# Transposing DMAs of the FFN norm issued from ScalarE's queue, with a reordered passage between the two FFNs and a last block in two halves

### What does this kernel compute?

```
# attention part: xn = ln1(x); k, v, r from mixes of xn and its shift by one token
x = x + r * wkv @ Wo
yn = _ln(x, ln2_g, ln2_b)
yp = _shift(yn)
kk = jnp.square(jax.nn.relu((0.5 * yn + 0.5 * yp) @ Wfk))
rr = jax.nn.sigmoid(yn @ Wfr)
attn = x + rr * (kk @ Wfv)
# layer
x = _layernorm(x + attn)                     # norm between
h = (x - mu) * rsqrt(var + EPS) * ln_gamma + ln_beta   # FFN norm
z = silu(h @ w1 + fc1_bias) @ w2 + fc2_bias
x = _layernorm(x + (x + 0.5 * z))            # last norm
```

### What was edited?

For all blocks, `turn_c`, the transposing DMA of the FFN norm, moves from SyncE's queue to ScalarE's, where it stands between the reciprocal roots of the tiles. VectorE writes the normalized tiles at other places: z1 after tile 2's sums, z2 and z3 after tile 3's. The gain and bias are applied to all 512 tokens at once instead of 384 and then 128, with 2 chunks on ScalarE and 6 on VectorE instead of 3 and 5, and `up` takes the chunks in the order in which they are written. From attention block 3 on, four receptance groups stand in the passage instead of three, the last k and v groups take accumulator banks 0 and 3, and the receptance groups the banks in another order.

In the last block the first 8 groups of `up` run in two halves of 256 tokens: the first half needs the transposes of tiles 0 and 1 only, and its gain and bias come before tile 3's sums. The last norm of that block takes its reciprocal root on ScalarE by logarithm and exponential.

```diff
@@ plan_of, b >= 3
-                 r=[48] * 3 + [64 + 2 * (c - 3) for c in range(3, 8)],
-                 t=[64, 64] + [65 + 2 * (c - 3) if c > 3 else 65 for c in range(2, 8)])
+                 r=[48] * 4 + [67, 69, 71, 72], t=[64, 64, 65, 66, 68, 70, 72, 73])
...
-TURN_ACT, TURN_DVE = (0, 1, 2), (4, 5, 6, 3, 7)
+TURN_ACT, TURN_DVE = (0, 1), (4, 5, 6, 2, 3, 7)
+UP_ORDER = (4, 0, 5, 6, 1, 2, 3, 7)
...
+                if b >= 3 and 20 <= i < 28:
+                    k = 4 + (i + 2) % 4
+                if b >= 3 and i in (18, 19):
+                    k = 3 * (i - 18)
+                    banks[b, i] = k, (v_d, 8 * (b - 1) + 5 + k)
+                    continue
...
+        def turned_part(b, part):
+            if b < NB - 1:
+                return d_trC, 64 * (b + 1), 0, 512
+            return (d_trL if part else d_trC), (32 if part else 64 * b + 32), 256 * part, 256
+
+        def up_bank(pos, m):
+            return ps[m % 8 if STAGES[pos] == (NB - 1, 1) else m % 4]
...
+                    if w == 1 and b >= 2 and m == 0:
+                        pe.wait_ge(a_ek, 8 * (b + 1) + 8)
+                    if w == 1 and b >= 2 and m == 3:
+                        pe.wait_ge(v_ekm, 8 * (b + 1) + 8)
+                for i, k in enumerate(UP_ORDER):
...
+            def up_part(pos, m, part):
+                b = NB - 1
+                tile = weights(pos, m // 2)
+                if part == 0 and m < 4:
+                    pe.wait_ge(v_d, 8 * b + 4 + m + 1)
+                elif part == 0:
+                    pe.wait_ge(a_fr, 8 * b + 8)
+                for i, k in enumerate(UP_ORDER):
+                    if m == 0 and k in TURN_ACT:
+                        pe.wait_ge(a_evC, 2 * b + 2 * part + TURN_ACT.index(k) + 1)
+                    elif m == 0:
+                        pe.wait_ge(v_evC, 6 * b + 6 * part + TURN_DVE.index(k) + 1)
+                    o = 1024 * (m % 2) + 128 * k
+                    c0 = 512 * k + 256 * part
+                    ins = pe.matmul(up_bank(pos, m)[:, 256 * part:256 * (part + 1)],
+                                    tile[:, o:o + 128], turned_of(b)[:, c0:c0 + 256],
+                                    start=(i == 0), stop=(i == KT - 1))
+                if part:
+                    ins.then_inc(p_up, 1)
...
+                halves = 8 if (b, w) == (NB - 1, 1) else 0
+                for part in range(2):
+                    for m in range(halves):
+                        up_part(pos, m, part)
+                for m in range(halves, 32):
                     up(pos, m)
...
@@ scalar
+            def turn_c(b, j):
+                if j == 0:
+                    act.wait_ge(p_up, 32 * POS[(0, 0) if b == 0 else (1, 0) if b == 1 else (b - 1, 1)]
+                               + 32)
+                act.wait_ge(v_zC, 4 * b + j + 1)
+                done = d_trL if b == NB - 1 and j >= 2 else d_trC
+                out = turned_of(b)[:].rearrange("p (c t) -> p c t", c=KT)
+                act.dma_start_transpose(out=out[:, :, 128 * j:128 * (j + 1)],
+                                        in_=z[j][:]).then_inc(done, 16)
...
+            def rstd_d(b, j):
+                table(EXPT)
+                act.wait_ge(v_agD, 4 * b + j + 1)
+                act.activation(out=rs["D"][:, 0, j:j + 1], in_=mv["D"][:, j:j + 1, 1], func=AF.Ln,
+                               bias=e5).then_inc(a_lnD, 1)
+                act.wait_ge(a_lnD, j + 1)
+                act.activation(out=rs["D"][:, 0, j:j + 1], in_=rs["D"][:, 0, j:j + 1],
+                               func=AF.Exp, scale=-0.5).then_inc(a_rsD, 1)
...
                     for j in range(TT):
                         rstd_c(b, j)
+                        if j == 2:
+                            turn_c(b, 0)
+                        if b == NB - 1 and j == 2:
+                            turn_c(b, 1)
+                            evict_c(b, 0)
+                        elif j == 3 and b < NB - 1:
+                            turn_c(b, 1)
                         rows.to(pos, 44 + j)
+                    turn_c(b, 2)
+                    turn_c(b, 3)
                     if b >= 2:
-                        evict_c(b, False)
-                        evict_c(b, True)
+                        evict_c(b, int(b == NB - 1))
...
@@ vector
                         if j == 1:
                             normal_c(b, 0)
-                        if j:
-                            normal_c(b, j)
+                        if j == (1 if b == NB - 1 else 2):
+                            normal_c(b, 1)
+                        if j == 2 and b == NB - 1:
+                            evict_c(b, 0)
+                        if j == 3:
+                            normal_c(b, 2)
+                            normal_c(b, 3)
                         if j == 3 and b >= 2:
-                            evict_c(b, False)
-                            evict_c(b, True)
+                            evict_c(b, int(b == NB - 1))
...
-                        if b == NB - 1:
-                            root_second(b, j, j + 1)
+                        if b == NB - 1 and j < TT - 1:
+                            ve.wait_ge(a_rsD, j + 1)
+                            minus_mean("D", j, j + 1, v_nD)
...
@@ sync
-                        if w == 0 and j == 2:
-                            turn_c(b, 0)
-                            turn_c(b, 1)
                     for q in range(first, 8):
-                        if w == 0 and q == 6:
-                            turn_c(b, 2)
-                            turn_c(b, 3)
                         next_load(pos, 24 + q)
```

More of the change, by code:

```diff
@@ L206, in build_program @@
         a_tr, a_evB, a_fr, a_up = sem("a_tr"), sem("a_evB"), sem("a_fr"), sem("a_up")
-        d_trB, d_trC, d_trC3 = sem("d_trB"), sem("d_trC"), sem("d_trC3")
+        d_trB, d_trC, d_trL = sem("d_trB"), sem("d_trC"), sem("d_trL")
         a_lnB, a_rsB = sem("a_lnB"), sem("a_rsB")
+        a_lnD, a_rsD = sem("a_lnD"), sem("a_rsD")
         a_lnC, a_rsC, a_evC = sem("a_lnC"), sem("a_rsC"), sem("a_evC")
@@ L476, in up @@
                 src = turned_of(b) if w else sums_of(b)
-                if m >= 4:
+                if m >= 8 and (b, w) == (NB - 1, 1):
+                    pe.wait_ge(a_up, 32 * pos + m - 7)
+                elif m >= 4:
                     pe.wait_ge(a_up, 32 * pos + m - 3)
@@ L481, in up @@
                     pe.wait_ge(v_acD if pw else v_d, 8 * pb + 4 + m + 1)
-                for i in range(KT):
-                    k = 4 * (i % 2) + i // 2
+                    if w == 1 and b >= 2 and m == 0:
[3 more added lines that the diff above has]
+                for i, k in enumerate(UP_ORDER):
                     if m == 0 and w == 0 and i == 0:
@@ L486, in up @@
                     if m == 0 and w == 1 and b < 2 and i == 0:
-                        pe.wait_ge(a_evC, 6 * b + 6)
-                        pe.wait_ge(v_evC, 10 * b + 10)
+                        pe.wait_ge(a_evC, 2 * b + 2)
+                        pe.wait_ge(v_evC, 6 * b + 6)
                     if m == 0 and w == 1 and b >= 2:
                         if k in TURN_ACT:
-                            pe.wait_ge(a_evC, 6 * b + 3 + TURN_ACT.index(k) + 1)
+                            pe.wait_ge(a_evC, 2 * b + TURN_ACT.index(k) + 1)
                         else:
-                            pe.wait_ge(v_evC, 10 * b + 5 + TURN_DVE.index(k) + 1)
+                            pe.wait_ge(v_evC, 6 * b + TURN_DVE.index(k) + 1)
                     o = 1024 * (m % 2) + 128 * k
-                    ins = pe.matmul(ps[m % 4][:], tile[:, o:o + 128], src[:, 512 * k:512 * (k + 1)],
+                    ins = pe.matmul(up_bank(pos, m)[:], tile[:, o:o + 128],
+                                    src[:, 512 * k:512 * (k + 1)],
                                     start=(i == 0), stop=(i == KT - 1))
                 ins.then_inc(p_up, 1)
+            def up_part(pos, m, part):
[17 more added lines that the diff above has]
+                    ins.then_inc(p_up, 1)
             def down(pos, hf, q, j):
@@ L507, in down @@
                     if hf == 0:
-                        pe.wait_ge(a_up, 32 * pos + 28 + j + 1)
+                        pe.wait_ge(a_up, 32 * pos + (24 if (b, w) == (NB - 1, 1) else 28) + j + 1)
                     elif w == 0:
@@ L539, in tensor @@
                 rescale = pos == POS[0, 1]
-                for m in range(32):
+                halves = 8 if (b, w) == (NB - 1, 1) else 0
[3 more added lines that the diff above has]
+                for m in range(halves, 32):
                     up(pos, m)
@@ L707, in rstd_c, with evict_c @@
                                func=AF.Exp, scale=-0.5).then_inc(a_rsC, 1)
-            def evict_c(b, last):
-                act.wait_ge(d_trC3 if last else d_trC, 16 * (b + 1) if last else 48 * (b + 1))
-                o, n = (384, 128) if last else (0, 384)
+            def turn_c(b, j):
[7 more added lines that the diff above has]
```

(47 more changed lines are left out.)

### What did one profiled run look like?

One profiled execution on the slowest core, in us unless ns is written; L12 is line 12 of the kernel. 1 busy time (PEld: TensorE's weight loads), 2 busy tenths in 40 slices (PEclk: granted clock), 3 DMA queues, 4 the chain that ended last, 5 costly groups with the idle time before them and its releaser, 6 DMA issues.

```text
span 2529.7 us, 36982 instructions; the slowest of 8 cores (2507.2 to 2529.7 us)
## 1 busy us (share of the span) xinstructions
PE 2396.2 (95%) x11008; PEld 1078.3 (43%) x11008; DVE 1233.2 (49%) x2270; ACT 832.7 (33%) x1355; POOL 204.4 (8%) x168
## 2 busy tenths in 40 slices
PE   5789999799999999999999999999999999999898
PEld 2344444334444444444444444444444444444343
DVE  5867665576433662345622654336633456223303
ACT  5353153141222524144331624216142343313040
POOL 1210210021010001100011001100011000110010
PEclk9999999899999999999999999999999999999999
DMA  9999768999855654564446645556455655445443
GB/s 171 244 229 215 160 191 192 192 218 223 228 176 193 198 139 164 172 217 167 150 150 192 218 149 167 167 185 200 145 160 173 225 167 154 154 146 191 138 150 121
DMA packets 203720, 454.71 MB, mean 180 GB/s; under 512 B 98128, under 2 KB 98128, under 8 KB 203536
## 3 DMA queue, kind: packets, MB, share of 16 engines
q1 hardware_dynamic: 189136, 399.93, 49.6%
q0 software_dynamic: 14400, 52.44, 13.5%
HBM read 422.94 MB, written 60.82 MB: 191 GB/s over the span
## 4 chain that ended last, share of the span: by engine, by line
PE 80%; DVE 8%; DMA 5%; issue 3%; ACT 2%; SPq 1%; DVEq 0%; POOL 0%; ACTq 0%; POOLq 0%
PE ps L515 31%; PE ps L495 29%; PE ps L440 4%; PE ps L460 4%; PE ps L415 3%; PE ps L422 3%; PE ps L375 3%; DMA x<-xcore 1%; PE ps L533 1%; DMA TC<-z 1%; SPq L1310 1%; DVE bsA L780 1%; DVE bb L945 1%; DVE z L813 1%; ACT um L600 1%
## 5 line engine op out<-in xcount | busy, mean ns | idle before, releaser
L515 PE MATMUL ps<-wF,hid 128*128 128x512 bf16 x4096 | 920.1, 380 | 11.1 <-DMA wF<-wfv 9.2
L515 PEld LDWEIGHTS ps<-wF,hid 128*128 128x128 bf16 x4096 | 400.6, 98 | 499.3 <-issue 20.1
L495 PE MATMUL ps<-TC,wF 128*128 128x512 bf16 x2048 | 463.7, 383 | 26.3 <-ACT TC L714 23.9
L495 PE MATMUL ps<-TB,wF 128*128 128x512 bf16 x2048 | 454.4, 380 | 2.1 <-ACT hid L749 2.0
L495 PEld LDWEIGHTS ps<-TC,wF 128*128 128x128 bf16 x2048 | 201.9, 99 | 274.3 <-issue 40.2
L495 PEld LDWEIGHTS ps<-TB,wF 128*128 128x128 bf16 x2048 | 200.2, 98 | 246.6 <-issue 8.2
L751 ACT ACTIVATE hid<-ps,vec 128x512 bf16<-128x512 f32 x256 | 175.8, 687 | 365.2 <-PE ps L495 364.8
L1061 DVE SCALAR_TENSOR_TENSOR acc<-acc,ps 128x512 f32<-128x512 f32 x64 | 43.7, 687 | 359.5 <-PE ps L515 359.4
L749 ACT ACTIVATE hid<-ps 128x512 bf16<-128x512 f32 x256 | 151.5, 593 | 174.7 <-PE ps L495 173.7
L1215 POOL TENSOR_TENSOR acc<-acc,b2q 128x1024 f32<-128x1024 f32 x32 | 75.3, 2352 | 1406.0 <-ACT acc L720 1406.0
L1115 DVE TENSOR_TENSOR hid<-hid 128x512 bf16<-128x512 bf16 x256 | 107.9, 426 | 96.3 <-ACT hid L749 95.8
(11 more groups left out here) (116 smaller groups left out, 1854.2 us busy)
## 6 DMA issues: line engine op xcount, KB each, us to landing
wF<-s_w SPq DMA_DIRECT2D x224, 512.0 KB, 3.8
wF<-s_fk SPq DMA_DIRECT2D x112, 512.0 KB, 4.9
wF<-s_fv SPq DMA_DIRECT2D x96, 512.0 KB, 3.3
wA<-s_kv SPq DMA_DIRECT2D x56, 512.0 KB, 4.9
x<-xcore SPq DMA_DIRECT2D x32, 512.0 KB, 7.9
wF<-wfv POOLq DMA_DIRECT2D x32, 512.0 KB, 8.2
wF<-q POOLq DMA_DIRECT2D x32, 512.0 KB, 9.3
s_w<-wF SPq DMA_DIRECT2D x32, 512.0 KB, 8.3
```

Of the source, the lines that this page charges most:

```text
L495: ins = pe.matmul(ps[m % 4][:], tile[:, o:o + 128], src[:, 512 * k:512 * (k + 1)], start=(i == 0), stop=(i == KT - 1))
L515: ins = pe.matmul(ps[j][:], hid[:, 512 * m + 128 * j:512 * m + 128 * (j + 1)], tile[:, 512 * u:512 * (u + 1)], start=(m == 0), stop=(m == 31))
```

### How fast was the old version?

| | before |
|---|---|
| median time (3 runs, 2530.11 to 2542.6) | 2530.82 us |
| time of the profiled execution | 2531.29 us |
| span of the profiled execution (core 4) | 2529.7 us |
| PE busy | 2396.2 us (95%) |
| DVE busy | 1233.2 us (49%) |
| ACT busy | 832.7 us (33%) |
| share of the chain that ended last: PE | 80% |
| granted clock of the cores | 0.982 to 0.988 |

### What did the forecast say?

TensorE was taken to bound the kernel; 10 us from five passages, 1 us in the last block and 2 us at the end sum to 13 us gained: 2518 us, range 2509 to 2530.

### Faster or slower?

The edit cost 1.1% of the run time.

The change made the kernel slower: the ratio of the times, after to before, is 1.0106 with a 95% interval of 1.0056 to 1.0157, about 27 us. Runs in which the cores of a die showed a lower granted clock, here two of the four of the changed kernel, are left out of all times and ratios; the other two took 2559.38 and 2564.01 us.

What follows compares the result with a forecast made beforehand.

Steps and rivals of the forecast that it cites:

- The landing: Block 4's passage between the two FFNs: the last transpose lands near 1546.7 us, about 1 us later than before.
- The issue: ScalarE issues three transposes in a row, an exponential between them; the last at 1543.4 us where it was 1542.7.
- Two microseconds gained in each of five passages: Blocks 2 to 6, between the FFNs: of 4.1 us of TensorE waits 2 are left; 10 us gained in all.
- The last block, 1 us: First half starts near 2402.5 us instead of 2407.27, second near 2412.5, tile 3 about 5 us later: 1 us gained.
- The end, 2 us: Between statistics and last scaling, 3.4 us: two ScalarE steps replace the Newton chain, about 2 us gained.
- The way it could end slower: Weight loads not held behind transposes in SyncE's order slow them by 4 us per passage: about 2538 us; slower 0.10.

### Why was the prediction wrong?

The forecast was 2518 us, 13 us faster; the changed kernel took 2559.38 and 2564.01 us, about 1% slower.

**Main cause.** On ScalarE's queue the transposing DMAs share the DMA engines with weight loads that SyncE issues at the same time. In blocks 2 to 6 a transpose then landed in 7.6 us at the median instead of 3.2 us, and TensorE waited 40.4 us there where it had lost 20.3 us before (12.8 us for TC and 7.5 us for a bank). Two runs show it. With everything else of the change kept and the transposes put back on SyncE's queue, a transpose landed in 3.4 us and the kernel took 2511.7 us, 1.0% faster than before (ratio 0.9898, interval 0.988 to 0.9915). With the transposes left on ScalarE's queue and the loads of blocks 2 to 6 held until they had landed, a transpose landed in 3.2 us and that wait fell to 1.3 us. So the queue as such is not slow, and the rest of the change is worth 1%; how that 1% divides among its parts no run shows.

**Why one queue protected them.** On SyncE's queue the loads issued after a transpose stood behind it. On two queues nothing orders them, and in one passage seven loads and four transposes kept the DMA engines 88% busy for 20 us. The Trainium skill ("DMA: Bandwidth & Descriptors", "Queues, rings and completion order" and "Issuing engines are not separate DMA queues") says that DMAs issued from SyncE and ScalarE run on the same 16 DMA engines, and that each engine goes round the queues packet by packet. The trace agrees that they share the engines: a transpose is 1056 packets of about 250 bytes (4224 for four), a load 144 of about 3.6 KB (1008 for seven), and the landing goes from 3.2 to 7.6 us when both run. It does not show turns packet by packet: in block 4 the first transpose was issued at 1558.74 us, and until 1563.1 us the DMA engines moved 348 packets, all of loads. With the loads held, the first packet of a transpose moved 1.1 us after its issue. Once it moves, such a packet takes some 21 ns in either case (27.4% of 16 engines' 20 us for 4224 packets beside loads, 57.4% of their 9.5 us with the loads held). So the transposes were not moved more slowly; they stood waiting while loads moved. What set their turn stays open, since the records do not name the engine of a packet.

Point by point, the steps of the prediction:

- *The landing.* For block 4 the forecast put the last issue at 1543.4 us, about 3 us after z3's start, and its landing near 1546.7 us, 3.3 us later: this is the step that failed. The time from issue to landing is that of the old queue (3.2 us at the median), kept for the new one, with the loads that now ran beside it left out. In block 4 the last transpose was issued 5.4 us after z3's start and took 6.1 us to land.
- *The issue.* The forecast gave an issue on ScalarE no price of its own; with three in a row it put the last one only 0.7 us later than before. An issue took 1.3 to 2.7 us in block 4's passage beside the loads, and 1.23 to 1.3 us with the loads held.
- *Two microseconds gained in each of five passages.* They lost instead: 20.1 us more of waits in the five, and on top of it the clock. After each long wait the granted clock was 0.50 for some microseconds; the first four groups of `up` took 8.7 to 9.9 us instead of the 7.07 us at full clock, about 11 us over the five passages. The kernel before had lost some 5.5 us in this way, all in blocks 2 and 3 (the first 32 matmuls of each took 10.1 and 10.2 us of matmul time instead of 7.4 us), so the change added about 5.6 us, a term that the sum did not have. With the transposes on SyncE's queue the five waited only 4.1 us (3.5 us for TC, 0.6 us for a bank), so the passage itself was under-sized: in waits alone it gains 16 us, where 10 were counted.
- *The last block, 1 us.* From the end of the first FFN to the end of eight groups of `up` it took 27.0 us before and 26.6 us after. With the transposes on SyncE's queue it took 19.1 us, since each half then waits 1.8 us and the clock stays up.
- *The end, 2 us.* Right: from the statistics to the last scaling, 3.6 us became 1.0 us.
- *Block 0, not in the sum.* ScalarE was held for 14 us by the issue of three transposes, and TensorE waited 7.4 us for the evictions behind them. The change was costed only where TensorE had waited before; moving an issue to an engine with other work puts its price on that work as well. With only the queue changed in the kernel before, this one wait was 19.3 us.
- *The way it could end slower.* Named, at 2538 us: weight loads, no longer held behind the transposes, slow them. The mechanism was right, at 10% of the chances. Its size was not: 4 us in each passage was close for the waits (20.1 us more in five), and the lower clock and block 0 came on top. And "no longer held" was half of it: with the waits for z that SyncE had before put back, but not the transposes, the kernel took 2609.63 us and a transpose 11.5 us to land, since the loads then started just as the last transposes did.

The sum that the traces give: 20.1 us of waits and 5.6 us of clock in five passages, 7.4 us in block 0, less 0.4 us in the last block and 2.6 us at the end, is 30.1 us; the spans differ by 32.7 us. The 2.6 us left were not followed singly; other waits of TensorE moved both ways (for the first z of the kernel 36.4 us before and 31.0 us after, for a weight load 6.0 us after alone).

### What carries over to other kernels?

A DMA that the critical path waits for is protected by its place in a queue as much as by its own length: before giving it a queue of its own, count what the other queues will have in flight at that moment, and take the landing time from rows in which that traffic runs. If it must move, hold the other queue's transfers until it has landed and check that they can afford to be late; a wait that merely delays them can bring them together. The Trainium skill ("DMA: Bandwidth & Descriptors", "Silent corruption: two transposing streams in flight at once") also warns that transposing DMAs in flight from two queues at once can corrupt each other's output; no run here shows it, and in the changed kernel's profile transposes of the two queues are issued at least 27 us apart.

### What was not expected of the hardware?

The issue itself grows when the DMA engines are busy: a transposing DMA took 1.23 us to issue from ScalarE with no load beside it, 1.3 to 2.7 us in the same passage beside loads, up to 9.5 us over the whole changed kernel, and ScalarE starts nothing else in that time. A wait of 5.5 us on TensorE was followed by 4.5 us at a granted clock of 0.50, so the wait cost 2.2 us more than it lasted; in the same passage with no wait, with the transposes on SyncE's queue, the granted clock stayed at 1.00. Not every wait did this: before, the low clock followed waits of 4.0 and 2.1 us in blocks 2 and 3, but not those of 1.8 to 3.2 us in blocks 4 to 6.
